# GNN edge network: GpSimd makes 2 of 8 pairs of y node by node, seven wide tiles, grouped node layers, packed loads

### What does this kernel compute?

```python
# x: (64, 128, 64), adj: (64, 128, 128), hidden size 128, all fp32
e_in = concat([x[i], x[j]])                         # for every pair of nodes (i, j)
node2edge = relu(e_in @ W_e1 + b_e1)                # y = relu(v[i] + u[j])
edge2edge = relu(node2edge @ W_e2 + b_e2)           # z, 128 x 128 x 128 values a batch
out = einsum('bij,bijh->bjh', adj, edge2edge)       # weighted sum over i
out = relu(out @ W_n1 + b_n1)
out = relu(out @ W_n2 + b_n2)
out = concat([x, out]) @ W_out + b_out
return layernorm(x + out)                           # no scale, no shift
```

### What does the change do?

GpSimd makes pairs 3 and 7 of each batch node by node, with 16 instructions of 128x128 that add and apply ReLU, and ScalarE's ReLU is left out for them. Seven tiles of a batch are wide in place of six, and ScalarE's sums of wide tiles go to PSUM, from where one copy a batch brings them to SBUF (in the last batch they go to SBUF at once). v and u of batches 1 to 7 come from four products early on. The node layers run for batches (0, 1), (2, 3), (4, 5), (6), (7), and their normalization moves to a later place. Weights come packed in three loads, W_e2 from ScalarE's queue; the first eight tiles of adj are laid out per partition in memory and come one by one, the next 16 in twos.

```diff
-WIDE = (2, 4, 6, 10, 12, 14)
+FIRST_TILES = 8
+WIDE = (1, 3, 5, 7, 9, 11, 13)
+LAST_WIDE = (1, 3, 5, 7, 9, 11, 13)
+DIRECT = (3, 7)
-PE_UV, PE_ROWS, PE_NODE = 1, 9, (4, 8, 13)
-ACT_UV, ACT_PREP, ACT_ROWS, ACT_NODE, ACT_ROOT = 1, 2, 6, (2, 5), 7
-DVE_NORM = (0, 1, 2, 3, 4)
+GROUPS = ((0, 1), (2, 3), (4, 5), (6,), (7,))
+PARTS = ((1, 5), (5, 8))
+PE_EARLY = (6, 9, 16, 18, 24)
+ACT_EARLY = ((0, 3), (0, 4), (1, 0), (1, 1), (1, 5))
+PE_NODE = (4, 7, 10)
+ACT_BIAS, ACT_PREP, ACT_NODE, ACT_ROOT = (0, 6), (1, 2), (2, 4), 5
+DVE_NORM = (26, 27, 28, 29, 30)
...
+        def direct(pair):
+            return pair > 2 and pair % PAIRS in DIRECT
...
 # SyncE
-            for t in range(CHUNK):
-                src = adj_t[0, t * TJ:(t + 1) * TJ, :].rearrange("j i -> (j i)")
-                sp.dma_start(adj_wide[:, 0, t].rearrange("p j i -> p (j i)"), src.partition_broadcast(H)
-                             ).then_inc(first_adj_in[t], DMA)
...
+            for t in range(5):
+                first_tile(t)
+            sp.dma_start(x_sb[:], x_ones).then_inc(x_in, DMA)
+            for t in range(5, FIRST_TILES):
+                first_tile(t)
+            for k in range(len(half_in)):
+                first_half(k)
...
 # GpSimd
-                    nc.gpsimd.tensor_tensor(y_ring[:, pair % Y_RING, lo:, :], v, u, ALU.add).then_inc(y_sum, 1)
...
+                if direct(pair):
+                    for n in range(2 * TJ):
+                        ins = nc.gpsimd.tensor_scalar(y[:, n, :], v_of(b), u_of(b)[:, at + n:at + n + 1], 0.0,
+                                                      ALU.add, ALU.max)
+                    ins.then_inc(y_sum, 1)
+                else:
+                    each_v = v_of(b).unsqueeze(1).broadcast_to(shape)
+                    each_u = u_of(b)[:, at + lo:at + 2 * TJ].unsqueeze(2).broadcast_to(shape)
+                    nc.gpsimd.tensor_tensor(y, each_v, each_u, ALU.add).then_inc(y_sum, 1)
...
 # ScalarE
+            act.dma_start(edge_sb[:], edge_pack).then_inc(edge_pack_in, DMA)
...
-                    if pair + 2 < PAIRS * B:
+                    if pair + 2 < PAIRS * B and not direct(pair + 2):
                         relu_y(pair + 2)
...
-                    ins = nc.scalar.activation(p, p, ACT.Copy,
-                                               accum_out=agg[:, b % 2, t * TJ + n:t * TJ + n + 1])
+                    if b == B - 1:
+                        to = agg[:, b, t * TJ + n:t * TJ + n + 1]
+                    else:
+                        to = wide_sums[:, b % 2, t * TJ + n:t * TJ + n + 1]
+                    ins = nc.scalar.activation(p, p, ACT.Copy, accum_out=to)
...
+            def save_wide(b):
+                act.wait_ge(wide_summed, wides(TILES * (b + 1) - 1))
+                step, count = WIDE[1] - WIDE[0], len(WIDE)
+                assert WIDE == tuple(range(WIDE[0], WIDE[-1] + 1, step))
+                pieces = [a.rearrange("p (t n) -> p t n", n=TJ)[:, WIDE[0]:WIDE[-1] + 1:step, :]
+                          for a in (agg[:, b, :], wide_sums[:, b % 2, :])]
+                nc.scalar.activation(pieces[0], pieces[1], ACT.Copy).then_inc(wide_saved, 1)
...
 # TensorE
-                    if t == PE_UV and b + 1 < B:
-                        vu_products(b + 1)
...
-                    if b and t in PE_NODE:
-                        node_product(b - 1, PE_NODE.index(t))
+                    if tile in PE_EARLY:
+                        early_product(PE_EARLY.index(tile))
+                    if b in ends and t in PE_NODE:
+                        node_product(ends[b], PE_NODE.index(t))
```

More of the change, by code:

```diff
@@ L37, in build_gnn @@
     HALF = BANK // N
-    assert N == 128 and H == 128 and TJ == 2 * HALF
+    assert N == 128 and H == 128 and TJ == 2 * HALF and CHUNK == 4 and TILES % CHUNK == 0
+    assert sum(GROUPS, ()) == tuple(range(B)) and all(len(g) <= 2 for g in GROUPS)
     with ExitStack() as ctx:
@@ new lines, in build_gnn @@
+        out_sb = sb("out_sb", [K, 2 * F])
+        w_out_x, eye = out_sb[:, 0:F], out_sb[:, F:2 * F]
+        neg_b_e2 = sb("neg_b_e2", [H, 1])
+        mean_x = sb("mean_x", [K, 1])
+        mean_h = sb("mean_h", [H, 1])
+        spare_x = sb("spare_x", [K, F])
+        spare_h = sb("spare_h", [H, F])
+        x_sb = sb("x_sb", [K, B, N])
+        adj_nat = sb("adj_nat", [N, B, N])
+        adj_wide = sb("adj_wide", [H, A_RING, CHUNK, TJ, N])
+        first_vu = sb("first_vu", [H, 2, N])
+        v = sb("v", [H, B, N])
@@ L85, in build_gnn @@
+        squares = sb("squares", [N, 2, F])
+        total = sb("total", [N, 2])
+        var4 = sb("var4", [N, 2])
+        inv2 = sb("inv2", [N, 2])
+        std = sb("std", [N, 2])
+        rstd = sb("rstd", [N, 2])
         quarter_eps = sb("quarter_eps", [N, 1])
-        y_out = sb("y_out", [N, 2, F])
+        y_out = sb("y_out", [N, 2, 2, F])
         root_in = sb("root_in", [N, 1])
@@ L107, in build_gnn @@
         eps_set = sem("eps_set")
-        first_adj_in = [sem(f"first_adj_in_{t}") for t in range(CHUNK)]
+        tile_in = [sem(f"tile_in_{t}") for t in range(FIRST_TILES)]
+        half_in = [sem(f"half_in_{k}") for k in range(2 * A_RING - FIRST_TILES // 2)]
         adj_in = [sem(f"adj_in_{s}") for s in range(A_RING)]
         vu_done = sem("vu_done")
-        vu_saved = sem("vu_saved")
+        first_saved = sem("first_saved")
+        early_mm = sem("early_mm")
+        early_saved = sem("early_saved")
+        b_wide_set = sem("b_wide_set")
         first_y_dve = sem("first_y_dve")
@@ L132, in build_gnn, with relus @@
         NORM = len(DVE_NORM)
[L133 to L136, removed]
+        LAST = len(GROUPS) - 1
+        ends = {group[-1] + 1: g for g, group in enumerate(GROUPS)}
         def wide(tile):
-            return tile % TILES in WIDE
+            return tile % TILES in (LAST_WIDE if tile // TILES == B - 1 else WIDE)
+        def direct(pair):
+            return pair > 2 and pair % PAIRS in DIRECT
+        def relus(pair):
+            return sum(not direct(n) for n in range(1, pair + 1))
         def wides(tile):
@@ L148, in freed, with vu_saves, v_of, u_of @@
             return before + (1 if wide(tile) else half + 1)
+        def vu_saves(b):
+            return 0 if b == 0 else 2 if b < PARTS[1][0] else 4
+        def v_of(b):
+            return v[:, b, :] if b else first_vu[:, 0, :]
+        def u_of(b):
+            return u[:, b, :] if b else first_vu[:, 1, :]
+        def flat(a):
+            return a.rearrange("p b n -> p (b n)")
         block = ctx.enter_context(nc.Block())
@@ L175, in _, with store @@
[L175 to L179, removed]
-                adj_chunk(c)
[L181 to L187, removed]
+            def store(g):
+                first, size = GROUPS[g][0], len(GROUPS[g])
+                sp.wait_ge(norm_step, NORM * (g + 1))
+                sp.dma_start(out[first:first + size].rearrange("b n f -> n b f"), y_out[:, g % 2, 0:size, :]
+                             ).then_inc(stored[g % 2], DMA)
@@ new lines, in _ @@
+            sp.dma_start(first_pack[:], pack).then_inc(first_pack_in, DMA)
+            for t in range(5):
[5 more added lines that the diff above has]
+                first_half(k)
+                if k == 1:
+                    sp.dma_start(node_sb[:], node_pack).then_inc(node_pack_in, DMA)
+                    sp.dma_start(out_sb[:], out_pack).then_inc(out_pack_in, DMA)
+                if k == 3:
+                    sp.dma_start(adj_nat[:], adj_n).then_inc(adj_nat_in, DMA)
@@ L189, in _ @@
+            for c in range(A_RING, CHUNKS):
+                adj_chunk(c)
+                if c == 19:
+                    store(0)
+                if c == 27:
+                    store(1)
+            for g in range(2, LAST + 1):
+                store(g)
+            sp.wait_ge(stored[0], DMA * (LAST // 2 + 1))
+            sp.wait_ge(stored[1], DMA * ((LAST + 1) // 2))
         @block.gpsimd
         def _(pool):
[L191 to L201, removed]
-                    nc.gpsimd.tensor_tensor(y_ring[:, pair % Y_RING, lo:, :], v, u, ALU.add).then_inc(y_sum, 1)
[L203 to L206, removed]
@@ new lines, in _ @@
+            for pair in range(FIRST_Y // 2, PAIRS * B):
+                b, p = divmod(pair, PAIRS)
+                if pair == FIRST_Y // 2:
+                    pool.wait_ge(first_saved, 1)
+                if b and p == 0:
+                    pool.wait_ge(early_saved, vu_saves(b))
+                if pair >= Y_RING:
+                    pool.wait_ge(z_ready, 4 * (pair - Y_RING + 1))
+                lo, at = max(0, FIRST_Y - 2 * pair) * TJ, p * 2 * TJ
+                y = y_ring[:, pair % Y_RING, lo:, :]
+                shape = [H, 2 * TJ - lo, N]
+                if direct(pair):
[7 more added lines that the diff above has]
+                    nc.gpsimd.tensor_tensor(y, each_v, each_u, ALU.add).then_inc(y_sum, 1)
+                if pair == PAIRS + 1:
+                    pool.wait_ge(out_pack_in, DMA)
```

(190 more changed lines are left out.)

227 lines of the change are left out of this document (85 added, 142 removed).

### What did one profiled run look like?

How to read it: one execution, slowest core, us unless ns; L and a number is a source line. 1 busy time by engine, 2 the same in 40 slices (tenths; PEclk the granted TensorE clock), 3 DMA queues, 4 the chain that set the end, 5 groups by cost and what they waited for, 6 DMA issues and landing times.

```text
span 274.4 us, 3874 instructions; the slowest of 8 cores (271.2 to 274.4 us)
## 1 busy us (share of the span) xinstructions
PE 249.5 (91%) x630; PEld 110.8 (40%) x630; DVE 244.5 (89%) x1389; ACT 242.6 (88%) x897; POOL 224.3 (82%) x68
## 2 busy tenths in 40 slices
PE   5789599999899999999899998999899998999843
PEld 2243234444444434443344434443444443344322
DVE  4776399999989999799979999799979999799971
ACT  5558679999998999899998999989998999989961
POOL 2950999999999999999988997989988997980000
PEclk9999979999999999999999999999999999999985
DMA  3899999999999999999999999948787791000000
GB/s 61 216 385 281 324 294 306 297 351 285 293 315 310 304 325 319 357 332 344 347 322 343 342 338 337 328 166 326 263 304 271 265 295 57 0 10 0 0 0 10
DMA packets 7688, 68.76 MB, mean 251 GB/s; under 512 B 2543, under 2 KB 2992, under 8 KB 3696
## 3 DMA queue, kind: packets, MB, share of 16 engines
q1 hardware_dynamic: 7664, 68.52, 76.2%
HBM read 68.26 MB, written 0.26 MB: 250 GB/s over the span
## 4 chain that ended last, share of the span: by engine, by line
ACT 48%; PE 24%; DVE 14%; DMA 8%; SPq 4%; issue 1%
ACT prod L231 26%; PE z_ps L414 20%; ACT y_ring L224 20%; DVE z_ps L337 8%; DMA adj_wide<-adj_t 8%; DVE prod L346 5%; SPq L177 2%; ACT node L259 1%; SPq L171 1%; PE node_bank L441 1%; ACT vu L217 1%; PE node_bank L442 1%; PE vu_bank L402 0%; PE vu_bank L401 0%; PE node_bank L435 0%
## 5 line engine op out<-in xcount | busy, mean ns | idle before, releaser
L414 PE MATMUL z_ps<-y_ring,w_e_sb 128*128 128x512 f32 x512 | 233.1, 605 | 5.5 <-ACT y_ring L224 4.7
L202 POOL TENSOR_TENSOR y_ring<-vu 128x2048 f32<-128x2048 f32 (+1 forms) x63 | 223.8, 3578 | 13.6 <-PE z_ps L414 8.4
L337 DVE SCALAR_TENSOR_TENSOR z_ps<-z_ps,neg_b_e,adj_wide 128x128 f32<-128x128 f32 x640 | 179.1, 355 | 6.3 <-DMA adj_wide<-adj_t 5.2
L414 PEld LDWEIGHTS z_ps<-y_ring,w_e_sb 128*128 128x128 f32 x512 | 94.2, 192 | 123.6 <-issue 77.8
L231 ACT ACTIVATE prod<-prod 128x128 f32<-128x128 f32 x384 | 112.6, 299 | 13.6 <-DVE prod L346 13.6
L224 ACT ACTIVATE y_ring<-y_ring 128x2048 f32<-128x2048 f32 (+1 forms) x63 | 117.5, 1886 | 7.5 <-POOL y_ring L202 7.5
L337 DVE DVE_READ_ACCUMULATOR z_ps<-z_ps,neg_b_e,adj_wide 128x1 f32 x640 | 91.7, 143 | 0.0
L231 ACT ACTIVATION_READ_ACCUMULATOR prod<-prod 128x1 f32 x384 | 73.5, 191 | 0.0
L346 DVE SCALAR_TENSOR_TENSOR prod<-z_ps,neg_b_e,adj_wide 128x1024 f32<-128x1024 f32 x48 | 61.5, 1280 | 4.0 <-DMA adj_wide<-adj_t 2.2
L354 DVE TENSOR_SCALAR var<-total 128x1 f32<-128x1 f32 x8 | 1.2, 155 | 13.2 <-ACT squares L265 13.2
L441 PE MATMUL node_bank<-w_out_x,x_ones 65*128 65x64 f32 x16 | 3.7, 316 | 5.4 <-ACT node L259 5.4
(11 more groups left out here) (41 smaller groups left out, 42.6 us busy)
## 6 DMA issues: line engine op xcount, KB each, us to landing
adj_wide<-adj_t SPq DMA_DIRECT2D x31, 2048.0 KB, 22.2
adj_wide<-adj_t SPq DMA_DIRECT2D x4, 512.0 KB, 10.8
adj_nat<-adj_n SPq DMA_DIRECT2D x1, 512.0 KB, 16.1
x_ones<-x_t SPq DMA_DIRECT2D x1, 256.0 KB, 11.5
out<-y_out SPq DMA_DIRECT2D x8, 32.0 KB, 9.4
w_n_sb<-w_n SPq DMA_DIRECT2D x2, 64.0 KB
first_pack<-pack SPq DMA_DIRECT2D x1, 97.5 KB
w_e_sb<-w_e SPq DMA_DIRECT2D x1, 64.0 KB, 2.1
```

The costliest lines, as they stand in the source:

```text
L202: nc.gpsimd.tensor_tensor(y_ring[:, pair % Y_RING, lo:, :], v, u, ALU.add).then_inc(y_sum, 1)
L337: ins = nc.vector.scalar_tensor_tensor(out=e, in0=e, scalar=neg_b_e2[:], in1=adj_of(tile)[:, n, :], op0=ALU.max, op1=ALU.mult, accum_out=a ...
L414: nc.tensor.matmul(z, w_e2_sb[:], y, start=True, stop=True).then_inc(z_ready, 1)
```

### What were the times without the change?

| what | value |
|---|---|
| time, median of 3 runs | 277.41 us (276.89 to 279.81) |
| profiled execution: time, span | 276.32 us, 274.4 us |
| busy PE, DVE, ACT, POOL | 249.5, 244.5, 242.6, 224.3 us |
| ReLU of pairs on ScalarE (line 224) from 40 to 240 us | 52, so 3.85 us a pair and 30.8 us a batch |
| DMA | 68.76 MB, mean 251 GB/s |
| largest parts of the chain of waits | ACT 48%, PE 24%, DVE 14%, DMA 8% |

### Faster or slower?

New time over old: 1.312, so slower.

The changed kernel takes 364.59 us (median of 4 runs, 363.88 to 364.82); the kernel before, beside it, took 277.15 us (276.53 to 279.81). The ratio is 1.312, with a 95% interval of 1.307 to 1.317. All eight cores are alike: spans of 360.3 to 362.1 us.

The account below looks back on a forecast made before the run. Four engines share the limit in the middle, VectorE, ScalarE and TensorE with GpSimd close behind, at 30.8 us a batch. 277.4 - 9.5 (batches) - 2.5 (start and end) gives about 266 us, range 258 to 279.

Parts of the forecast that it names:

- the price of the new instruction: GpSimd, node-by-node pairs: 0.25 us for each of 32 instructions, 29.5 us a batch; 0.29 us allowed before it becomes the limit.
- The forecast of the other side: GpSimd: 0.42 us per 128-element instruction if nothing overlaps, 34.9 us a batch, about 308 us; slower by over 1%: 0.17.
- The gain elsewhere: Middle of the kernel: VectorE and ScalarE relieved together, a batch about 1.2 us shorter, 8 batches 9.5 us.
- the start and end: Finer, packed first loads give back about 2 us from 20 to 54 us; the end gives about 0.5 us.

### Why was the prediction wrong?

**The main cause.** The time is GpSimd's. It makes a node of y, 128x128 values with ReLU, in 0.690 us, so a pair of tiles in 11.0 us where the wide add takes 3.6 us. Two such pairs of the eight raise a batch on GpSimd to 43.5 us, and its work fills the time from 5.3 to 348.6 us of the 364.6 us measured. With those pairs alone put into the kernel before, it took 367.6 us; with them alone taken out of the changed kernel, 276.1 us.

**The step that failed** was the price of the new instruction. The prediction reckoned that GpSimd may spend 0.29 us on each of the 32 new instructions in a batch of 30.8 us before it becomes the limit, and then estimated 0.25 us, arguing that an instruction with one tensor input and no waits between must be cheaper than the 0.313 us of the 64-element add. No row priced that operation. There was no room for an error either: in the batch of 29.6 us that the forecast itself counted on, GpSimd may spend only 0.25 us. And the prediction called GpSimd close behind the other engines where its own row has GpSimd busy for all of the 34 us. Measured, the argument about the input goes the other way: with the 16 instructions written as two-tensor adds of the same size (ReLU left out) one takes 0.356 us, and with one tensor and a scalar per partition it takes 0.580 us for the add alone and 0.690 us with the maximum. The Trainium skill, in "GPSIMD Engine Reference", section 3.1, has about 2.6 cycles an element for the two-input add, put down to its two inputs sharing one port, and 1.03 for bodies of one or two operations. At the 1.2 GHz that the page reckons with, the latter makes 128 elements about 0.11 us, an estimate from the page; the trace disagrees, since 128 further elements of the two-step instruction took 0.424 us.

**The forecast of the other side** had the right mechanism, GpSimd as the limit, and too low a price. It drew a line through two sizes of the add, 0.42 us for 128 elements and 308 us in all. For the add the line was fair (0.356 us measured); the mistake was to carry it over to another operation. Its chance of 17% and a range that ended at 279 us took a missing price for a known one.

**The gain elsewhere** was sized on engines that share the limit: some 1.2 us a batch off VectorE and ScalarE, 9.5 us in all, and 2.5 us at the start and end. The relief in the middle is there. In the stretch from 88 to 122 us VectorE fell from 32.6 to 31.1 us and ScalarE from 32.6 to 28.9 us when the two pairs were made by the cheap add without ReLU. ScalarE gave more than was counted, in part because its sums into PSUM pace at 0.25 us, not 0.29. But that kernel took 279.1 us beside 278.6 us of the kernel before. TensorE, which the prediction had left at 33.0 of 34 us and at the clock of 1.00 of the trace before, became the limit: its granted clock fell to 0.91 on average. In the stretches at 1.00 its products came at 28.4 to 29.8 us a batch by core, about the 29.6 us forecast; at 0.81 at 33.4 to 35.1 us; in the kernel before at 31.0 to 31.2. So the fall of the clock used up the gain in that kernel. But each fall there came within 0.9 us before and 3.4 us after the end of a pair whose ReLU was left out. With ReLU on all pairs and every other part of the change kept, the clock stood at 0.81 for 0 to 30 us of 200, not for 83 to 91. Whether the change would have reached 266 us with such pairs at 3.6 us and their ReLU done therefore stays open, and what made the clock fall was not tried by itself. Nor does a run price the start and the end by themselves.

**The clock** did not matter for the change as measured. There TensorE waits for GpSimd and is idle for up to 5.2 us at a time, and its clock of 0.90 in the middle of the kernel costs next to nothing on a chain that is 89% GpSimd and 2% TensorE.

### What carries over to other kernels?

An engine with 2 us of slack in a batch of 31 us is no place for a new kind of instruction whose price no trace shows: work out what the price may be at most, and if the estimate is as near to that as 0.25 to 0.29 us, measure a block of such instructions first. A price holds for its operation: on GpSimd the add with a scalar per partition cost 1.6 times the two-tensor add of the same size. Where four engines stand within a few per cent of one another, relieving two of them is worth at most what the third allows, at the clock that it gets. And an experiment that leaves a step out also changes the values that the next engine works on: here the clock fell behind the very pairs whose ReLU was left out, so the experiment could not settle what the rest of the change is worth.

### What did the runs show of the hardware?

- GpSimd, 128 elements a partition in fp32, pace in blocks of 16: two-tensor add 0.356 us, add of a scalar per partition 0.580 us, the same with a maximum behind it 0.690 us. The last at 256 elements: 1.114 us. In the changed kernel the blocks kept their pace from the first, at 11 us, to the last, at 337 us.
- ScalarE sums a row of 128 values faster when the sum goes to PSUM: 0.25 us an instruction, against 0.29 us to SBUF. From the timeline of the changed kernel (start, duration), first a batch in the middle, then the last batch, where the same line writes its sums to SBUF:

```profile
100.09 0.30 ACT L296 ACTIVATE prod<-prod 128x128 f32<-128x128 f32 x1
100.29 0.16 ACT L296 ACTIVATION_READ_ACCUMULATOR prod<-prod 128x1 f32 x1
100.34 0.31 ACT L296 ACTIVATE prod<-prod 128x128 f32<-128x128 f32 x1
...
336.94 0.30 ACT L296 ACTIVATE prod<-prod 128x128 f32<-128x128 f32 x1
337.14 0.19 ACT L296 ACTIVATION_READ_ACCUMULATOR prod<-prod 128x1 f32 x1
337.23 0.30 ACT L296 ACTIVATE prod<-prod 128x128 f32<-128x128 f32 x1
```

- TensorE's granted clock can stand at 0.81, a value between the levels of 2.4 GHz (1.00) and 1.2 GHz (0.50). With two pairs of eight left without ReLU it changed between 1.00 and 0.81 on all cores, falling about when such a pair ended: on core 0 it came to a mean of 0.91 and stood at 0.81 for some 16 of the 34 us from 88 to 122. The kernel before held 1.00 from 60 to 220 us on all eight cores, with TensorE idle for about 5 of those 160 us. The Trainium skill, in "TensorE: Matmul & The Clock Gate", part 1 on the clock gate, names a third state at 13/16 (0.812), put down to a limit of peak current over a die; the value agrees with the 0.81 here. That it was this limit no run shows, and not always did a whole die go down: with all pairs by the wide add and their ReLU, cores 6 and 7 stood at 0.81 for 30 us from 40 to 240, cores 4 and 5 of the same die not at all.
